# First half's expert choice moved behind the last maximum, its normalisation to ScalarE and GpSimd, third score bank back earlier

**Trace summary.** The page is one execution under the profiler, slowest core; times in us unless marked ns, Lnnn a source line. Parts: engine busy times, 40 slices in busy tenths (PEclk is TensorE's granted clock), DMA queues, the critical chain, the costliest instruction groups (busy, mean ns, idle before and its releaser), DMA issues.

```text
span 398.8 us, 10371 instructions
## 1 busy us (share of the span) xinstructions
PE 378.0 (95%) x4317; PEld 247.5 (62%) x4318; DVE 244.6 (61%) x498; ACT 212.1 (53%) x375; POOL 138.2 (35%) x137
## 2 busy tenths in 40 slices
PE   7999888999999999998989999999999999999992
PEld 3465563444444454444534443899989997997991
DVE  7887969988989888679799620477233232230310
ACT  4569637887878888557668979421221212212120
POOL 8239883330411406003026241115733131413322
PEclk9999989999999999999999999999999999999997
DMA  7226015556392947914005198521544122232242
GB/s 265 96 101 95 25 32 80 92 140 206 89 307 40 301 120 228 291 41 143 2 2 202 53 346 310 161 81 51 182 92 60 28 40 41 41 43 29 36 120 28
DMA packets 22957, 46.26 MB, mean 116 GB/s; under 512 B 4464, under 2 KB 15344, under 8 KB 22064
## 3 DMA queue, kind: packets, MB, share of 16 engines
q0 software_dynamic: 9536, 31.47, 29.2%
q1 hardware_dynamic: 12988, 13.87, 13.5%
q10 hardware_dynamic: 388, 0.27, 0.2%
HBM read 23.63 MB, written 16.65 MB: 101 GB/s over the span
## 4 chain that ended last, share of the span: by engine, by line
PE 72%; DVE 20%; issue 4%; ACT 2%; POOL 1%; DVEq 0%; POOLq 0%; ACTq 0%
PE psum L1534 68%; DVE mem L1209 12%; DVE mem L1154 1%; PE psum L1853 1%; PE psum L1698 1%; ACT mem L1013 1%; DVE mem L1120 1%; DVE mem L1257 1%; PE psum L1724 1%; PE psum L1742 1%; DVE mem L1164 1%; ACT mem L1019 0%; POOL mem L642 0%; DVE mem L1291 0%; DVE mem L1124 0%
## 5 line engine op out<-in xcount | busy, mean ns | idle before, releaser
L1534 PE MATMUL psum<-mem 128*32 128x256 f32 (+9 forms) x4185 | 364.9, 363 | 11.1 <-DVE mem L1209 5.8
L1534 PEld LDWEIGHTS psum<-mem 128*32 128x32 f32 (+6 forms) x4185 | 234.3, 124 | 133.2 <-DVE mem L1209 31.5
L1209 DVE TENSOR_REDUCE mem<-psum 128x1 f32<-128x1024 f32 x128 | 152.1, 1218 | 28.5 <-PE psum L1534 28.1
L1019 ACT ACTIVATE mem<-psum 128x512 f32<-128x512 f32 x216 | 122.9, 598 | 41.6 <-PE psum L1534 39.3
L1044 ACT ACTIVATE mem<-psum 128x384 f32<-128x384 f32 (+3 forms) x32 | 14.6, 456 | 67.8 <-PE psum L1534 67.8
L808 POOL DMA_INDIRECT sum_d<-mem x17 | 26.7, 1570 | 64.0 <-ACT mem L1052 38.6
L756 POOL DMA_DIRECT2D mem<-gate_up x21 | 15.5, 745 | 75.4 <-DMA mem<-mem 75.4
L1402 DVE COPY mem<-mem 128x3 f32<-128x3 f32 x18 | 3.2, 176 | 52.2 <-PE psum L1853 52.2
L1415 DVE TENSOR_TENSOR mem<-mem,psum 128x384 f32<-128x384 f32 (+3 forms) x32 | 16.1, 506 | 28.5 <-ACT mem L1047 26.6
L1052 ACT ACTIVATE mem<-psum,mem 128x256 f32<-128x256 f32 x18 | 8.5, 474 | 41.1 <-PE psum L1534 38.7
L1013 ACT ACTIVATE mem<-psum 128x1024 f32<-128x1024 f32 x20 | 19.6, 1024 | 3.5 <-PE psum L1534 3.4
(11 more groups left out here) (139 smaller groups left out, 203.3 us busy)
## 6 DMA issues: line engine op xcount, KB each, us to landing
xg_d<-mem POOLq DMA_DIRECT2D x8, 1165.5 KB, 13.9
mem<-gate_up POOLq DMA_DIRECT2D x8, 688.0 KB
mem<-gate_up POOLq DMA_DIRECT2D x8, 624.0 KB
mem<-down POOLq DMA_DIRECT2D x4, 1024.0 KB, 9.9
mem<-mem SPq DMA_DIRECT2D x54, 64.0 KB, 3.2
mem<-mem SPq DMA_DIRECT2D x18, 128.0 KB, 4.4
mem<-xg_d SPq DMA_DIRECT2D x16, 129.5 KB, 2.3
mem<-x SPq DMA_DIRECT2D x4, 256.0 KB, 3.7
```

What stands on the lines that cost most here:

```text
L1019: nc.scalar.activation(prob[:, t % 8], psum[:, score_bank(n, t)], ACT.Exp, scale=HD ** -0.5).then_inc(exp_ready, 1)
L1209: V.tensor_reduce(mx[:, par, k:k + 1], banks(2 * (k % 2), 2), AX.X, ALU.max).then_inc(max_ready, 1)
L1534: return nc.tensor.matmul(*a, **k)
```

**Starting point.**

| | before |
|---|---|
| time, median of 3 | 400.92 us (399.83 to 401.22) |
| time of the profiled execution | 400.98 us |
| its span in the profile | 398.8 us |
| TensorE busy | 378.0 us (95%) |
| VectorE busy | 244.6 us (61%) |
| ScalarE busy | 212.1 us (53%) |
| GpSimd busy | 138.2 us (35%) |

**Reference program.**

```python
x = hidden_states                                     # [1, 1024, 256], float32
h = layernorm(x)
q, k, v = h @ Wq.T, h @ Wk.T, h @ Wv.T                # 16 heads of 16; q and k rotated
mem_out = linear attention (elu + 1) of q, k, v
attn = softmax(q k^T / 4) v                           # per head, 1024 x 1024
x = x + (g * mem_out + (1 - g) * attn) @ Wo.T         # g = sigmoid(gate), per head
h = layernorm(x)
logits = h @ router_w.T                               # 8 experts, the best 2 per token, softmax of the two
y_e = (silu(h @ gate_w[e].T) * (h @ up_w[e].T)) @ down_w[e].T     # hidden size 688
out = x + sum over the token's two experts of weight * y_e
```

**Patch.** The normalised rows of the first half are now written by ScalarE (one activation per 128 rows, in steps 37 to 40 counted from the start of unit 4), and GpSimd makes the shift for them and their second copy; before, VectorE wrote both copies in eight operations. VectorE now only takes the logits out of PSUM in unit 5. Maxima of logits, indices, choice, weights, ranks and slots go to steps 212 to 222. Bank 7 returns to the scores at step 24 of unit 5 (before: not in that unit) and serves them from the start of unit 6. In unit 5 VectorE leaves two of the four steps of the mixing to GpSimd, as in the units before. The scatter is issued behind the gate and up weights of expert 6 rather than ahead of them, and `FIRST_X` goes from step 242 to step 248.

```diff
--- before.py
+++ after.py
@@ -337,17 +337,17 @@
 
         TAIL = ALL - LEAD + 4
         LAST = STEPS * (UNITS - 1)
-        FIRST_X = ALL - 14
+        FIRST_X = ALL - 8
 
 
 
 
         TURN, RETURN = 9, 15
-        RETURNS = {NQ: 29, NQ + 1: STEPS, NQ + 2: RETURN}
+        RETURNS = {NQ: 29, NQ + 1: 24}
 
         def has_seven(n):
             u, r = n // STEPS, n % STEPS
-            return n >= PEEL and (r >= RETURNS.get(u, RETURN) or r < TURN - 2 and u != NQ + 2)
+            return n >= PEEL and (r >= RETURNS.get(u, RETURN) or r < TURN - 2)
 
         RING, at_step = [], {4: -1, 5: -2, 7: -3}
         for n in range(TAIL):
@@ -378,17 +378,16 @@
             19: (0, "wo", 0), 22: (0, "wo", 1),
             STEPS + 12: (0, "xn2T", 2), STEPS + 13: (0, "copy", 2), STEPS + 14: (0, "xn2T", 3),
             STEPS + 15: (0, "copy", 3), STEPS + 17: (0, "logits", 0),
-            STEPS + 27: (0, "rank", 0),
-            3 * STEPS - 3: (1, "combT", 0), 3 * STEPS + 2: (1, "wo", 0), 3 * STEPS + 6: (1, "wo", 1)}.items()}
+            3 * STEPS - 4: (0, "rank", 0), 3 * STEPS - 2: (1, "combT", 0), 3 * STEPS + 2: (1, "wo", 0), 3 * STEPS + 6: (1, "wo", 1)}.items()}
 
 
         SIDE = {NQ * STEPS + n: w for n, w in {
             21: ("add", 0), 23: ("stats", 0), 25: ("add", 1), 27: ("stats", 1), 29: ("stats", 2), 31: ("stats", 3),
-            33: ("spread", 0), 35: ("norm", 0), 37: ("norm", 1), 39: ("norm", 2), 41: ("norm", 3),
-            43: ("norm", 4), 45: ("norm", 5), 47: ("norm", 6), 49: ("norm", 7),
-            STEPS + 19: ("best", 0), STEPS + 21: ("index", 0), STEPS + 23: ("chosen", 0),
-            STEPS + 25: ("weights", 0), STEPS + 29: ("slots", 0), STEPS + 31: ("slots", 1),
-            STEPS + 33: ("base", 0)}.items()}
+            33: ("spread", 0), STEPS + 19: ("logits", 0),
+            3 * STEPS - 12: ("best", 0), 3 * STEPS - 11: ("index", 0), 3 * STEPS - 10: ("chosen", 0),
+            3 * STEPS - 9: ("weights", 0), 3 * STEPS - 4: ("slots", 0), 3 * STEPS - 3: ("slots", 1),
+            3 * STEPS - 2: ("base", 0)}.items()}
+        NORMS = {NQ * STEPS + 37 + k: k for k in range(4)}
 
         def shares(qd):
             return omg.rearrange("p (q j) -> p q j", q=NQ)[:, qd].unsqueeze(1).to_broadcast([P, 4, 4])
@@ -757,11 +756,12 @@
 
             def mix(u):
 
+                qd, hf = u % NQ, u // NQ
                 pool.wait_ge(oT_read, 4 * u + 1)
-                nc.gpsimd.tensor_tensor(den_g, den_r, shares(u), ALU.mult).then_inc(oT_read, 1)
+                nc.gpsimd.tensor_tensor(den_g, den_r, shares(qd), ALU.mult).then_inc(oT_read, 1)
                 pool.wait_ge(lin_scaled, 2)
                 pool.wait_ge(oT_read, 4 * u + 3)
-                nc.gpsimd.tensor_tensor(mixed(u), mixed(u), linear(u, 0), ALU.add).then_inc(oT_read, 1)
+                nc.gpsimd.tensor_tensor(mixed(qd), mixed(qd), linear(qd, hf), ALU.add).then_inc(oT_read, 1)
 
             FILLS = [(0,), (1, 2), (3, 4), (5, 6, 7)]
             pool.wait_ge(xg_set, 1)
@@ -789,16 +789,24 @@
                 pool.wait_ge(top_ready, hf + 1)
                 nc.gpsimd.tensor_tensor(pw_e, e_base, pw_d, ALU.pow).then_inc(pexp_ready, 1)
 
-            reciprocal_root(slice(0, 4), 5)
-            for u in (UNITS - 2, UNITS - 1):
+            def stage(u):
                 pool.wait_ge(av_ps, 8 * (u - 1))
                 stage_v(u, u % 2, u % NQ)
-                if u == UNITS - 2:
-                    second_exp(0)
-                    load_gate_up(NQ + 1)
+
+            reciprocal_root(slice(0, 4), 5)
+            pool.wait_ge(rstd_ready, 5)
+            nc.gpsimd.tensor_tensor(shift[:, 0:4], less[:, 0:4], rstd[:, 0:4], ALU.mult).then_inc(shift_ready, 1)
+            stage(UNITS - 2)
+            mix(NQ)
+            pool.wait_ge(xn2_ready, 4)
+            nc.gpsimd.tensor_copy(xn2[:, :, 1, 0:H], xn2[:, :, 0, 0:H]).then_inc(xn2_ready, 4)
+            load_gate_up(NQ + 1)
+            stage(UNITS - 1)
+            second_exp(0)
+            load_gate_up(NQ + 2)
             pool.wait_ge(xg_filled, 16 * (E + 1))
+            pool.wait_ge(xn2_ready, 8)
             scatter(0)
-            load_gate_up(NQ + 2)
 
             def load_down(chunks):
                 for c in chunks:
@@ -996,6 +1004,14 @@
                     act.wait_ge(xn2T_ps, 2 * hf + n - 1)
                     nc.scalar.copy(xn2T[:, n - 2], psum[:, bank(hf, n + 2)]).then_inc(xn2T_ready, 1)
 
+            def second_norm(n):
+
+                if n == 0:
+                    act.wait_ge(shift_ready, 4)
+                    act.wait_ge(xg_filled, 16 * (E + 1))
+                nc.scalar.activation(xn2[:, n, 0, 0:H], x[:, n], ACT.Identity, bias=shift[:, n:n + 1],
+                                     scale=rstd[:, n:n + 1]).then_inc(xn2_ready, 1)
+
             def osb_copy(u, par):
                 act.wait_ge(av_ps, 8 * u + 8)
                 act.wait_ge(lin_scaled, 2)
@@ -1026,6 +1042,8 @@
 
                 if r == 2 and t > 3 and not (isinstance(n, int) and n >= TAIL):
                     osb_copy(u - 1, (t // STEPS - 1) % 2)
+                if isinstance(n, int) and n in NORMS:
+                    second_norm(NORMS[n])
                 if isinstance(n, int) and n in POST:
                     hf, f, k = POST[n]
                     if f == "copy":
@@ -1280,21 +1298,21 @@
                 if last:
                     link(ins)
 
-            def second_norm(hf, k, n):
+            def second_norm(k, n):
                 if k == n == 0:
-                    dve.wait_ge(rstd_ready, 5 + hf)
-                    if hf:
-                        dve.wait_ge(scattered[0], 16 * K * 4)
-                    else:
-                        dve.wait_ge(xg_filled, 16 * (E + 1))
-                m = 4 * hf + n
+                    dve.wait_ge(rstd_ready, 6)
+                    dve.wait_ge(scattered[0], 16 * K * 4)
+                m = 4 + n
                 V.tensor_scalar(xn2[:, n, k, 0:H], x[:, m], mv[:, m, 0:1], rstd[:, m:m + 1],
                                 ALU.subtract, ALU.mult).then_inc(xn2_ready, 1)
 
-            def best(hf):
+            def take_logits(hf):
 
                 dve.wait_ge(lg_ps, hf + 1)
                 V.tensor_copy(lg, psum[:, bank(hf, 6), 0:4 * E].rearrange("p (n e) -> p n e", e=E)).then_inc(lg_read, 1)
+
+            def best(hf):
+
                 dve.wait_ge(lg_read, hf + 1)
                 for n in range(4):
                     ins = V.max(top[:, n], lg[:, n])
@@ -1317,6 +1335,8 @@
             def row_weights(hf):
 
                 dve.wait_ge(pexp_ready, hf + 1)
+                if not hf:
+                    dve.wait_ge(xg_filled, 16 * (E + 1))
                 link(V.tensor_scalar(pw_s, pw_e, 1.0, None, ALU.add))
                 link(V.reciprocal(xn2[:, :, 0, H], pw_s))
                 V.tensor_tensor(xn2[:, :, 1, H], xn2[:, :, 0, H], pw_e, ALU.mult)
@@ -1353,14 +1373,14 @@
                     dve.wait_ge(lin_ready, len(LIN))
                     V.reciprocal(lin_r, lin_raw[:, :, P:]).then_inc(lin_inv, 1)
                 if r in (TURN + 1, TURN + 3) and t > STEPS:
-                    if isinstance(u, int) and u > NQ:
+                    if isinstance(u, int) and u > NQ + 1:
                         if r == TURN + 1:
                             mix(u - 1, (u + 3) % NQ, 1)
                     elif r == TURN + 1:
                         mix_sums(u - 1)
                     else:
                         mix_outputs(u - 1, (u + 3) % NQ)
-                if isinstance(n, int) and n == TAIL + 6:
+                if isinstance(n, int) and n == TAIL + 8:
                     dve.wait_ge(combT_ps, 3)
                     V.tensor_copy(combT[:, 0], psum[:, bank(1, 0)]).then_inc(combT_ready, 1)
                 if isinstance(n, int) and n == LAST + 3:
@@ -1376,9 +1396,9 @@
                     if f == "stats":
                         second_stats(0, k, last=k == 3)
                     if f == "spread":
-                        spreads(0, 4)
-                    if f == "norm":
-                        second_norm(0, k // 4, k % 4)
+                        spreads(0, 4, first=True)
+                    if f == "logits":
+                        take_logits(0)
                     if f == "best":
                         best(0)
                     if f == "index":
@@ -1467,10 +1487,11 @@
             xgT_copy(2)
             hidden_half(1, 0)
             for n in range(4):
-                second_norm(1, 0, n)
+                second_norm(0, n)
             hidden_half(1, 1)
             for n in range(4):
-                second_norm(1, 1, n)
+                second_norm(1, n)
+            take_logits(1)
             best(1)
             best_index()
             choose(1)
@@ -1664,6 +1685,8 @@
                         pe.wait_ge(oT_read, 4 * u - (t > STEPS))
                     if isinstance(u, int) and u == NQ:
                         pe.wait_ge(x2_ready, 2)
+                    if isinstance(u, int) and u == NQ + 1:
```

(5 more changed lines are left out.)

**Outcome.** Run time went up by 2.2%.

The changed kernel is slower: 408.86 us median (408.27 to 411.18) against 400.72 us in the same measurement, a ratio of 1.022 with a 95% interval of 1.0195 to 1.0246. The profiled execution took 409.36 us, its span is 407.4 us (before 398.8 us).

A forecast was written before the change was run, and what follows sets the result against it. The prediction took TensorE as the proper limit, held up by VectorE: 3.8 us of gain less a 2 us wait for rows gives 1.8 us, 2.4 us with the third bank's return, so 398.5 us, between 395.5 and 401.5 us.

The forecast's parts named there:

- faster: Whole kernel: faster by over 0.3%, chance 0.66, against 0.22 for within 0.3% and 0.12 for slower.
- The undisturbed rate: TensorE's 17.8 matmuls per us in an undisturbed stretch; at it, steps 180 to 211 lose 2.8 us of 25.07 us.
- The norms on VectorE: Half unit before steps 180 to 211: VectorE's 0.40 us norms between maxima cost some 2 us, counted as gain.
- The power and shift on GpSimd and the four activations: GpSimd's two operations precede ScalarE's activations; with two score banks a late ScalarE holds TensorE: 1 us off the gain.
- The time at which the rows land: Expert 0's rows, scattered until 242.2 us, there at 247 us; TensorE asks at 245 us and waits 2 us.
- the strongest way to the other side: Row load beside 4 MB of down weights lands 4 us later, stalling attention's end: 402.3 us; slower had chance 0.12.
- 3.8 us of gain: Steps 180 to 211 and the half unit before: about 4.8 us to be had, less 1 us.
- 0.6 us more for the third bank: Allowance for the third score bank's return, raising the predicted net gain from 1.8 to 2.4 us.

**Why the prediction was wrong.**

The prediction said 398.5 us, between 395.5 and 401.5 us, and faster with a chance of 0.66. The kernel takes 408.86 us where it took 400.72 us.

**The main cause.** TensorE stands still for 8.5 us inside the last unit of the attention, at the first turning of expert rows, because the rows are not there. With the choice of experts behind the last maximum (and the scatter behind expert 6's weights, which accounts for 3.0 us), the scatter of the rows to HBM is issued from 230.9 to 241.0 us instead of from 212.5 to 222.6 us, and it lands at 244.0 us. The load of the first rows then takes 8.0 us, since GpSimd has issued 4 MB of down weights at 241.0 us, right behind the scatter. With those weights held back until the rows had landed, the load took 2.04 us, the wait was 2.3 us and the kernel took 403.63 us, ratio 1.0065 (1.0038 to 1.0091). With the first turning also six steps later there was no wait at that point, and it took 400.92 us, ratio 1.0009 (0.9985 to 1.0033): level with the kernel before.

**The undisturbed rate as the measure of the gain: right for one part.** The prediction read 2.8 us of loss out of the 32 steps with the choice in them (25.07 us against 22.2 us). They now take 22.35 us: 2.7 us gained. The norms moved alone left them at 25.01 us, so taking the choice out and bringing the third score bank back did it; which of the two, was not separated. Of the gain, 0.4 us came back: the eight small matmuls of the ranks are now in the tail, where the stretch from the turning of unit 5's outputs to that of unit 6's went from 20.17 us (236.56 - 216.39) to 20.61 us (235.55 - 214.94).

**The norms on VectorE as a cause of lost time: wrong.** The prediction put 2 us of the half unit before on the norm of 0.40 us between two maxima, and expected to have them. It counted eight periods of one maximum in 13.96 us; between the maxima that begin at 185.03 and 198.99 us there are seven, of 1.99 us each. That would make the loss against its rate of matmuls 4.5 us and not 3.2 us, and shows that the rate was no measure there: TensorE was busy for 12.90 of the 13.96 us, and between 180 and 200 us it waited 1.5 us for VectorE in all, 1.0 us of it for maxima. The stretch became slower instead: unit 6's last maximum, which ends it, went from 198.99 to 200.21 us. Moved alone, the norms made the kernel 402.32 us, ratio 1.0047 (1.002 to 1.0074). TensorE's waits for maxima fell from 1.0 to 0.3 us, a wait of 0.4 us for ScalarE came in place, and the 16.5 us up to the turning of unit 4's outputs became shorter by 0.07 us only; in the 7.92 us behind the turning of the normalised rows TensorE runs 121 matmuls with or without the norms on VectorE. What changed is the hand-over of the mixing: VectorE's product has to wait for its own later step behind a maximum, then GpSimd adds for 0.73 us, and TensorE's turning of the normalised rows waits 2.0 us for it where it waited 0.5 us. The power and shift on GpSimd and the four activations, for which the prediction took off 1 us, cost no visible wait beyond these 0.4 us.

**The time at which the rows land: mis-sized, and this made most of the loss.** The prediction had the scatter end at 242.2 us (241.0 us measured) and TensorE ask at 245 us (243.7 us): both good. It gave landing and load together 5 us as an estimate, and so a wait of 2 us. They took 4.0 + 8.0 = 12.0 us, and the wait was 8.5 us. The 5 us would have been nearly right without the weights beside the load (3.75 + 2.04 = 5.8 us with the weights held back). The prediction named this very mechanism as the strongest way to the other side, at 4 us more and 402.3 us (398.5 us and 4 us make 402.5 us), but not as the likeliest case. Before, the row load was issued at 229.7 us, ahead of the down weights at 232.1 us; that order was in the trace of the kernel before, and the change reverses it.

By the Trainium skill, "DMA: Bandwidth & Descriptors", section "Issuing engines are not separate DMA queues", transfers of GpSimd and of SyncE run on the same 16 engines and interleave. The trace agrees: 2.04 us for the row load with the weights held back, 7.98 us with them beside it.

**What turned the sign: the wait and the missing gain together.** With the down weights held back the wait was 2.3 us, about what the prediction had allowed for, and the kernel was still slower than before, by 0.65%. The prediction set 3.8 us of gain, and 0.6 us more for the third bank, against that wait; the traces have 0.7 us. So even with the wait sized rightly the forecast "faster" would have failed.

From the first turning to that of unit 7's outputs 9.62 us passed; with TensorE kept busy during the wait by matmuls whose result is not used, 8.28 us. That is 1.3 us by the traces. With the down weights held back the clock fell as well, and 9.17 us passed: 0.9 us. The wait of 2.3 us and this 0.9 us less the gain of 0.7 us make 2.5 us, near the 2.6 us by which that kernel's ratio of 1.0065 is above the kernel before. The whole kernel's time with TensorE kept busy, 408.62 us, is too near 408.86 us to show it. The Trainium skill, "TensorE: Matmul & The Clock Gate", section "Part 1: The HAM clock gate (the "warmup" mystery)", has these two levels, 1.2 and 2.4 GHz; the rows of 0.50 and 1.00 agree.

The sum of what was found, by the starts of the same TensorE instructions in the profiled executions of the kernels after and before. At the turning of unit 4's outputs the one after was 0.27 us ahead (187.44 against 187.71 us), nearly all of it from before the changed steps. The hand-over cost 1.49 us, the stretch with the choice gained 2.67 us, the ranks took back 0.44 us: 1.01 us ahead when the last unit's scores reach step 242. Then came 8.5 us of waiting and 1.4 us of slower work: 8.9 us behind. The span grew by 8.6 us.

**What to carry to other kernels.**

When work moves off a busy engine to a later time, follow its results to their last consumer: the scatter, its landing and the load behind it set the time here, and the engine that was relieved did not. A small load on the critical chain should be issued ahead of bulk transfers, or the bulk should wait for it; 4 MB beside it made 2.04 us into 7.98 us. Holding the bulk back has its own price: a later row load then took 13.3 us beside it, where it had taken 3.4 us. Before a busy engine is called the limit, compare the bottleneck's own rate in a stretch with and without the suspected work.

**What the runs showed of the hardware.**

- A row load of 129.5 KB from HBM took 2.04 us with no weights beside it and 7.98 us with 4 MB of weights issued 3 us ahead, while the DMA engines moved 373 to 428 GB/s. Issued 2.5 us ahead of the same 4 MB, in the kernel before, it took 3.1 us.
- The last scatter's rows landed 3.99 and 3.75 us after its issue began, in the changed kernel and in the one with the weights held back: landing took that long with and without bulk transfers right behind it.
- A pause of 2.3 us of TensorE was already followed by 2 us at a granted clock of 0.50; the 9.17 us of work behind it took 0.9 us longer than at 1.00.
- Held back, the down weights slowed a later row load instead, from 3.4 to 13.3 us, and TensorE waited 1.58 us for it: the order of a small load and a bulk one mattered at both places where they met.
